# Row sums of the softmax moved from TensorE to GpSimd for 14 of 16 heads, and first-stage statistics issued earlier

### Which function is being tuned?

```python
x = x + layernorm(attention(layernorm(x)))     # 16 heads of 128, causal, 2048 tokens, projections Wq, Wk, Wv, Wo with biases
x = x + layernorm(ffn(layernorm(x)))
# ffn: h = bitlinear(x, w_up); h = square(relu(h)); out = bitlinear(h, w_down)
# bitlinear: activations quantised to 8 bits per row, weights to -1, 0, 1 by w / mean(|w|)
# softmax(scores) = exp(s) / sum over keys of exp(s)
```

### What does the change do?

For heads 0 to 13 GpSimd adds the exponentials of a query block, unit by unit, into a float32 tile of 128x1024 (`acc`, two of them). VectorE adds its two halves and splits the sum into two bf16 parts; TensorE sums these over the partitions with two matmuls per query block. A buffer of exponentials is released by GpSimd too. The reciprocal and the scaling of a block come one unit later, as do some norm matmuls and the stores of the output on GpSimd's queue. The 0/1 tile of the quantiser is written in fp8. In the first stage VectorE's statistics run two tiles further ahead and ScalarE's normalisation one; in the output projection four transposes come one tile later.

```diff
@@ -35,14 +35,15 @@
 WU = 1024
 NWU = 2 * 16 * SLW // WU
 ST_SLOTS = 5 * NU
-TOT_AT = 5 * NU + 3
-QZ_FROM = TOT_AT + 3
+TOT_AT = 5 * NU + 4
+QZ_FROM = TOT_AT + 2
 QZ_SLOTS = 14 * NU - QZ_FROM
 QZ_TAIL = NT
 QZ_MAIN = NWU - QZ_TAIL
+HACC = 14
 Q1_AT = (6, 8, 10, 12)
 Q1_PUT = ((0, 3), (1, 1), (1, 3), (2, 1))
-NORM_AT = (7, 8, 9, 10, 13, 14, 16, 17)
+NORM_AT = (8, 9, 10, 11, 14, 15, 16, 17)
 
 
 def unit_parts(qb, p):
@@ -169,7 +170,11 @@
     sq = [at(f"sq{i}", 178176 + 1024 * i, 512, BF16) for i in range(4)]
     bv_b = at("bv_b", 182272, 512)
     wbuf = [at(f"wbuf{i}", 184320 + 4096 * i, WU) for i in range(4)]
-    wq_n = at("wq_n", 200704, WU, BF16)
+    wq_n = at("wq_n", 200704, WU, F8)
+    acc = [at(f"acc{i}", 147456 + 4096 * i, 1024) for i in range(2)]
+    s_t = at("s_t", 155648, 512)
+    s_hi = at("s_hi", 157696, 512, BF16)
+    s_lo = at("s_lo", 158720, 512, BF16)
     tq = [at(f"tq{i}", 202752 + 1024 * i, WU, F8) for i in range(4)]
 
     xt = [at("xt0", 98304, D), at("xt1", 106496, D), at("xt2", 184320, D), at("xt3", 192512, D)]
@@ -449,6 +457,34 @@
         wv_load(0)
         e.wait_ge(ln1_stats, 10)
         wkq_load(1)
+        def acc_unit(g):
+
+            hd, i = divmod(g, NU)
+            qb, p = UNITS[i]
+            hq = 4 * hd + qb
+            ac = acc[hq % 2]
+            e.wait_ge(exp_done, g + 1)
+            if p >= 2 * qb:
+                e.wait_ge(mask_done, masks_before(hd, i) + 1)
+            if p == 0 and hq >= 2:
+                e.wait_ge(sum_split, hq - 1)
+            if g >= 1:
+                e.wait_ge(acc_done, g)
+            pt = p_t[g % 3]
+            if p == 0 and qb == 0:
+                e.memset(ac[:, 512:640], 0.0)
+                e.tensor_copy(out=ac[:, 0:512], in_=pt[:, 0:512])
+                e.tensor_copy(out=ac[:, 640:1024], in_=pt[:, 512:896]).then_inc(acc_done, 1)
+            elif p == 0:
+                e.tensor_copy(out=ac[:], in_=pt[:]).then_inc(acc_done, 1)
+            elif p < 2 * qb:
+                e.tensor_tensor(out=ac[:], in0=ac[:], in1=pt[:], op=ALU.add).then_inc(acc_done, 1)
+            else:
+                (_, qa, na, oa), (_, qc, nc_, oc) = unit_parts(qb, p)
+                e.tensor_tensor(out=ac[:, qa:qa + na], in0=ac[:, qa:qa + na], in1=pt[:, oa:oa + na], op=ALU.add)
+                e.tensor_tensor(out=ac[:, 512 + qc:512 + qc + nc_], in0=ac[:, 512 + qc:512 + qc + nc_],
+                                in1=pt[:, oc:oc + nc_], op=ALU.add).then_inc(acc_done, 1)
+
         for hd in range(H):
             if hd + 2 < H:
                 wkq_load(hd + 2)
@@ -457,18 +493,27 @@
             if hd == 12:
                 e.wait_ge(v_mm, 4 * NT)
                 e.wait_ge(pv_mm, 12 * NU)
-            for qb in range(4):
+            for i, (qb, p) in enumerate(UNITS):
+                if hd < HACC:
+                    acc_unit(hd * NU + i)
+                if i - 1 not in FIRST or hd + qb == 0:
+                    continue
+                hq = 4 * hd + qb - 1
                 if hd == 14 and qb == 3:
+                    o_store(hq)
+                    wo_load(2, 2)
                     e.wait_ge(q_mm, 4 * H)
                     for k in range(4):
                         wo_load(3, k)
                     e.dma_start(out=bo_b[:], in_=bo_in.partition_broadcast(128)).then_inc(bo_ld, 16)
-                o_store(4 * hd + qb)
-                if 12 <= hd < 15:
-                    wo_load(hd - 12, qb)
-                if hd == H - 1 and qb < 2:
-                    ob_load(qb)
-                    xr_load(qb)
+                    continue
+                o_store(hq)
+                if 48 <= hq < 60:
+                    wo_load((hq - 48) // 4, hq % 4)
+                if hq in (60, 61):
+                    ob_load(hq - 60)
+                    xr_load(hq - 60)
+        o_store(4 * H - 1)
         for i in range(NT):
             if i == 14:
                 for k in range(4, NSL):
@@ -559,7 +604,8 @@
             e.wait_ge(wu_ld[u % 4], 16 * (NWU // 4 + u // 4 + 1))
             if u >= 1:
                 e.wait_ge(qz_done, u)
-            e.tensor_scalar(out=wq_n[:], in0=wbuf[u % 4][:], scalar1=nth_w[:, k:k + 1], scalar2=None, op0=ALU.is_le)
+            e.tensor_scalar(out=wq_n[:], in0=wbuf[u % 4][:], scalar1=nth_w[:, k:k + 1], scalar2=None, op0=ALU.is_le,
+                            saturate=False)
             e.drain()
             if u >= 4:
                 e.wait_ge(qz_spilled[u % 4], 16 * (u // 4))
@@ -578,6 +624,18 @@
             e.tensor_scalar(out=th_w[:], in0=s_w[:], scalar1=0.5, scalar2=None, op0=ALU.mult)
             e.tensor_scalar(out=nth_w[:], in0=s_w[:], scalar1=-0.5, scalar2=None, op0=ALU.mult)
             e.drain().then_inc(th_done, 1)
+
+        def split_sums(hq):
+
+            hd, qb = divmod(hq, 4)
+            e.wait_ge(acc_done, hd * NU + UNITS.index((qb, 2 * qb + 1)) + 1)
+            if hq >= 1:
+                e.wait_ge(sum_mm, hq)
+            e.tensor_tensor(out=s_t[:], in0=acc[hq % 2][:, 0:512], in1=acc[hq % 2][:, 512:1024], op=ALU.add)
+            e.drain()
+            e.tensor_copy(out=s_hi[:], in_=s_t[:])
+            e.drain()
+            e.tensor_tensor(out=s_lo[:], in0=s_t[:], in1=s_hi[:], op=ALU.subtract).then_inc(sum_split, 1)
 
         def o_out(hq):
             hd, qb = divmod(hq, 4)
@@ -593,16 +651,17 @@
             e.drain()
             square(2 * tb + 1, qh[0], tb)
 
-        ln1(0)
+        for i in range(3):
+            ln1(i)
         for i in range(4):
-            ln1(i + 1)
             y1_out(i)
+            ln1(i + 3)
         qk0_out(0)
         for t in range(NT):
             if t + 4 < NT:
                 y1_out(t + 4)
-            if t + 5 < NT:
-                ln1(t + 5)
+            if t + 7 < NT:
+                ln1(t + 7)
             v_out(0, t, BANK[4 + t % 2])
             if t % 4 == 1:
                 for n in range(2):
@@ -615,18 +674,23 @@
             for i, (qb, p) in enumerate(UNITS):
                 g = hd * NU + i
                 hq = 4 * hd + qb
+                if i in FIRST and 1 <= hq <= 4 * HACC:
+                    split_sums(hq - 1)
                 if hd + 1 < H and i - 1 in NORM_AT:
                     n = NORM_AT.index(i - 1)
+                    if n == 3:
+                        hq -= 1
                     norm_reduce(norm_index(hd + 1, n), hd + 1, n, o_bank(hq + 1))
                     if n == 7:
                         cap_of(hd + 1)
+                    hq = 4 * hd + qb
                 if p >= 2 * qb:
                     w = 512 if p == 2 * qb else 256
                     e.wait_ge(exp_done, g + 1)
                     pv = p_t[g % 3][:, 0:2 * w].rearrange("p (a b) -> p a b", b=w)[:, :, 0:128]
                     e.tensor_tensor(out=pv, in0=pv, in1=tri[:].rearrange("p (a b) -> p a b", b=128),
                                     op=ALU.mult).then_inc(mask_done, 1)
-                if i in FIRST and hq >= 1:
+                if i - 1 in FIRST and hq >= 1:
                     o_out(hq - 1)
                 for c in fill_halves(hd, i):
                     if c % 2 == 1 and 8 <= c < 16:
@@ -819,12 +883,17 @@
             e.wait_ge(s_mm, g + 1)
             if g >= 3:
                 e.wait_ge(pv_mm, g - 2)
+                if g - 3 < HACC * NU:
+                    e.wait_ge(acc_done, g - 2)
             e.activation(out=p_t[g % 3][:, 0:w], in_=S2[g % 2][:, 0:w], func=ACT.Exp, bias=negC[:, hd:hd + 1],
                          scale=1.0).then_inc(exp_done, 1)
 
         def reciprocal(hq):
             hd, qb = divmod(hq, 4)
-            e.wait_ge(pv_mm, hd * NU + UNITS.index((qb, 2 * qb + 1)) + 1)
+            if hd < HACC:
+                e.wait_ge(sum_mm, hq + 1)
+            else:
+                e.wait_ge(pv_mm, hd * NU + UNITS.index((qb, 2 * qb + 1)) + 1)
             if hq >= 2:
                 e.wait_ge(o_evac, hq - 1)
             e.activation(out=rcp_t[hq % 2][:], in_=sum_bank(hq), func=ACT.Ln, bias=e35_t[:],
@@ -834,16 +903,17 @@
                          scale=-1.0).then_inc(rec_done, 1)
 
         e.wait_ge(const_done, 1)
-        ln1(0)
+        for i in range(2):
+            ln1(i)
         for i in range(4):
-            ln1(i + 1)
             y1_out(i)
+            ln1(i + 2)
         k_out(0, 0, BANK[6])
         for t in range(NT):
             if t + 4 < NT:
                 y1_out(t + 4)
-            if t + 5 < NT:
-                ln1(t + 5)
+            if t + 6 < NT:
+                ln1(t + 6)
             if t % 4 == 3 and t + 1 < NT:
                 k_out(0, t // 4 + 1, BANK[6])
         neg_cap(0)
@@ -856,10 +926,11 @@
                 for c in fill_halves(hd, i):
                     if c % 2 == 1 and c < 8:
                         k_out(hd + 1, c // 2, PROJ)
-                if i in LAST:
-                    reciprocal(4 * hd + qb)
+                if i in FIRST and g > 0:
+                    reciprocal(4 * hd + qb - 1)
                 if i == 18 and hd < 15:
```

(41 more changed lines are left out.)

### Where does the old version spend its time?

How to read it: one execution, slowest core, us unless ns; L and a number is a source line. 1 busy time by engine, 2 the same in 40 slices (tenths; PEclk the granted TensorE clock), 3 DMA queues, 4 the chain that set the end, 5 groups by cost and what they waited for, 6 DMA issues and landing times.

```text
span 2442.2 us, 32793 instructions; the slowest of 8 cores (2427.6 to 2442.2 us)
## 1 busy us (share of the span) xinstructions
PE 2266.3 (93%) x11266; PEld 1057.0 (43%) x11266; DVE 1310.8 (54%) x2014; ACT 781.2 (32%) x1009; POOL 168.5 (7%) x304
## 2 busy tenths in 40 slices
PE   3789999989999999988999899999999999999998
PEld 2344444434444444433434344454445444544443
DVE  3535666665656666666336876165427433643513
ACT  4423344434444433444542121142014202421221
POOL 0000000000001000000110001000000000000000
PEclk9899999999999999999999999999999999999999
DMA  8427777773547554577456445213522251224221
GB/s 211 138 52 196 209 219 216 207 224 104 153 142 177 162 140 127 143 192 196 88 168 228 168 147 190 84 56 117 191 69 79 95 189 53 87 102 165 79 70 69
DMA packets 101104, 348.19 MB, mean 143 GB/s; under 512 B 11952, under 2 KB 28368, under 8 KB 94160
## 3 DMA queue, kind: packets, MB, share of 16 engines
q1 hardware_dynamic: 64512, 201.36, 25.9%
q0 software_dynamic: 36432, 144.74, 21.9%
HBM read 329.27 MB, written 50.33 MB: 155 GB/s over the span
## 4 chain that ended last, share of the span: by engine, by line
PE 79%; DVE 6%; DMA 4%; issue 4%; ACT 3%; DVEq 3%; ACTq 0%; POOL 0%; SPq 0%; POOLq 0%
PE psB L936 15%; PE psA L1185 13%; PE psA L1166 11%; PE psB L945 7%; PE psB L1166 7%; PE psA L1132 5%; PE psB L1185 5%; PE psB L1040 4%; PE psB L1043 4%; DMA wbuf<-wffl 3%; PE psA L1010 3%; PE psB L1132 2%; PE psT L1104 2%; PE psB L952 1%; DVE stats L513 1%
## 5 line engine op out<-in xcount | busy, mean ns | idle before, releaser
L822 ACT ACTIVATE pt<-psA,negC 128x1024 bf16<-128x1024 f32 (+1 forms) x320 | 313.8, 982 | 461.0 <-PE psA L1010 460.6
L1185 PE MATMUL psA<-wst,q2fm 128*128 128x512 fp8e4 x1536 | 336.6, 379 | 0.0
L1166 PE MATMUL psA<-wst,q1fm 128*128 128x512 fp8e4 x1280 | 280.2, 379 | 0.0
L936 PE MATMUL psB<-y_fm,wk 128*128 128x512 bf16 x1024 | 242.6, 385 | 16.9 <-DVE vg L525 6.7
L945 PE MATMUL psB<-wv,y_fm 128*128 128x512 bf16 x1024 | 247.0, 389 | 4.0 <-DVE qh L530 4.0
L936 PE MATMUL psB<-y_fm,wq 128*128 128x512 bf16 x1024 | 239.7, 382 | 9.2 <-DVE qh L530 5.3
L1185 PEld LDWEIGHTS psA<-wst,q2fm 128*128 128x128 bf16 x1536 | 149.0, 98 | 175.2
L1040 PE MATMUL psB<-pt,ones_bf 128*128 128x512 bf16 (+3 forms) x640 | 171.3, 350 | 41.0 <-DVE pt L627 32.5
L1166 PEld LDWEIGHTS psA<-wst,q1fm 128*128 128x128 bf16 x1280 | 124.9, 98 | 150.2
L554 DVE TENSOR_REDUCE wst_c<-wbuf 128x1 f32<-128x1024 f32 x128 | 153.0, 1211 | 52.3 <-DMA wbuf<-wffl 52.3
L566 DVE SCALAR_TENSOR_TENSOR tq<-wbuf,th_w,wq_n 128x1024 fp8e4<-128x1024 f32 x128 | 164.4, 1284 | 19.4 <-issue 2.0
(11 more groups left out here) (117 smaller groups left out, 2280.4 us busy)
## 6 DMA issues: line engine op xcount, KB each, us to landing
wbuf<-wffl SPq DMA_DIRECT2D x256, 512.0 KB, 4.8
wst<-t_sp POOLq DMA_DIRECT2D x128, 512.0 KB, 4.5
xt<-x SPq DMA_DIRECT2D x16, 1024.0 KB, 11.7
t_sp<-tq SPq DMA_DIRECT2D x128, 128.0 KB, 2.7
xr<-x POOLq DMA_DIRECT2D x16, 1024.0 KB, 6.8
out<-hb SPq DMA_DIRECT2D x16, 1024.0 KB, 4.5
wk<-wkl POOLq DMA_DIRECT2D x16, 512.0 KB, 8.5
wq<-wql POOLq DMA_DIRECT2D x16, 512.0 KB, 11.9
```

The lines of the kernel that those rows point to most:

```text
L822: e.activation(out=p_t[g % 3][:, 0:w], in_=S2[g % 2][:, 0:w], func=ACT.Exp, bias=negC[:, hd:hd + 1], scale=1.0).then_inc(exp_done, 1)
L936: mm = e.matmul(bank, w[:, c * 128:(c + 1) * 128], y1_fm[:, c * S + r * 512:c * S + (r + 1) * 512], start=(c == 0), stop=(c == DC - 1))
L1166: mm = e.matmul(ffn_bank(gu), q1fm[:, c * 512 + t * 128:c * 512 + (t + 1) * 128], wslice(si, c % 8), start=(c == 0), stop=(c == DC - 1))
L1185: mm = e.matmul(ffn_bank(gu), q2fm[c // 16][:, (c % 16) * 512 + t * 128:(c % 16) * 512 + (t + 1) * 128], wslice(si, c % 8), start=(c == 0) ...
```

### What were the times without the change?

| | |
|---|---|
| median of 3 runs | 2442.28 us (2438.32 to 2443.72) |
| profiled execution | 2443.74 us, span of the slowest core 2442.2 us |
| busy in the span: PE / DVE / ACT / POOL | 2266.3 / 1310.8 / 781.2 / 168.5 us |
| 0 to 200 us: PE / DVE / ACT / POOL | 134.3 / 81.9 / 78.7 / 10.9 us, granted PE clock 0.93 |
| 240 to 1180 us (heads): PE / DVE / ACT / POOL | 875.5 / 591.0 / 384.3 / 56.4 us, granted PE clock 0.99 |
| K projections of 12 heads (PE, L936): first and last start | 401.7 and 1186.0 us |
| 1500 to 2442 us (feed-forward): PE | 929.2 of 942 us, granted PE clock 1.00 |

### Did it help?

The edit cost 6.1% of the run time.

The changed kernel is slower: 2587.19 to 2593.16 us, against 2438.32 to 2443.72 us before. The ratio is 1.0607, 95% interval 1.0586 to 1.0629. Executions in which one die or both took over 1% longer at a lower clock are left out throughout, and medians are therefore not used.

What follows compares the result with a forecast made beforehand. The prediction took TensorE to bound the attention stage: 2442 us before, less 79 for matmuls, plus 22 for new waits, less 7 for earlier statistics, gives 2378 us, range 2345 to 2490.

Steps and rivals of the forecast that it cites:

- GpSimd keeps up, so it costs little.: Attention stage: the sums cost GpSimd about 36 us a head against some 59 us available, so it keeps up on average.
- the strongest way to slower: Heads with quantising: GpSimd and VectorE exclude each other at SBUF, 75 us a head against 65, about 2500 us; slower 0.32.
- TensorE bounds the heads, so 79 us of matmuls come off the end.: Attention stage: TensorE busy 875.5 of 940 us; 103 us of row sums leave, 24 us return, net 79 us less.
- The closing sums cost 22 us.: Attention stage: TensorE's waits for closing sums and for exponentials with unread buffers cost 0.4 us per block, 56 blocks, 22 us.
- Statistics further ahead recover 7 us.: First stage: of TensorE's 57.3 us of waits for normalised tiles, statistics further ahead recover perhaps 7 us.

### Why was the prediction wrong?

I forecast 2378 us, faster, with 2345 to 2490 us as the range; the kernel takes about 2589 us, beyond the range and on the other side.

**Main cause.** GpSimd's additions read SBUF while VectorE runs operations with two inputs there, and the two exclude each other for the length of an operation. VectorE's quantising operation over 128x1024 rose from 1284 to 1677 ns, its squares of Q from 425 to 1097 ns; masks and norm maxima came late, and TensorE waited for them: 120 us for the norm maxima and 61 for the masks, where it had been 10 and 30. With GpSimd's sums cut to 8 columns, all else in place, the heads (from the first to the last head's cap, the value that its exponentials subtract) fell from 1243.4 to 1073.7 us on core 0: 170 us. In reverse, the same additions put into the kernel before, with nothing waiting for them, made it 4.5% slower, about 110 us. It is the reading that does it: with GpSimd about as busy but only writing constants, the quantising operation was back at 1285 ns and the kernel at 2436 us.

**"GpSimd keeps up, so it costs little."** This step failed. The sizes were near: a full add takes 2.12 to 2.14 us when not held up, against my estimate of twice 1.28, and all of GpSimd's arithmetic about 38 us a head against my 36. Whether an engine keeps up says nothing of what it does to its neighbour. I named exactly this as the strongest way to slower, priced it at 2500 us and gave slower 0.32. Even that price was too low: I charged the exclusion only to the heads with quantising, as time added to GpSimd's. But VectorE also has masks, squares and sums with two inputs in the heads that only reduce weights. 20 exponentials make a head; 44 of them started in 170 us there, 77 us a head, where the kernel before took 71 (42 in 150). With quantising it was 39 to 40 in 170, 85 to 87 us a head.

**"TensorE bounds the heads, so 79 us of matmuls come off the end."** This step failed too: none of the 79 us came off. In the changed kernel TensorE was busy as long as before in the heads (960 against 961 us), because its granted clock was 0.93 instead of 0.99 while it stood idle for 284 us instead of 72. I had put the clock at nothing. Even without GpSimd's sums the premise was weak, at a TensorE busy 93% of that stretch. The kernel before with 91 us of row-sum matmuls left out was only 37 us faster in the heads, 1033.7 to 996.6. Of the other 54 us, 34 were idle time, about 23 of it in waits for VectorE and 8 for ScalarE, and 20 were slower matmuls at a clock of 0.98 instead of 0.99. By the same proportion some 32 us (79 x 37 / 91, an estimate) were there to win.

**"The closing sums cost 22 us."** Too small. Three operations of 684, 428 and 692 ns per block, 101 us of VectorE in all, cost 40 us when GpSimd does not hold them up (heads on core 0: 1073.7 us with them, 1033.6 with them cut to 8 columns). Held up by GpSimd they took 184 us of VectorE's time, and cutting them in the changed kernel gave 71 us between the slowest cores, 81 on core 0. The remaining 32 us or so of the possible gain were gone even with both engines' new work cut to 8 columns. About 11 of them, one wait of TensorE, came with that experiment's own edit, a memset and drain behind which GpSimd stood still for 16.7 us. The rest lies in the new order, in its longer chain per block (GpSimd, VectorE, TensorE, ScalarE) or in what the short operations still cost. No run separates these; the cause of that part stays open.

**"Statistics further ahead recover 7 us."** Right in kind, six times too small: the first head starts 41 us earlier, and the kernel before with that order alone takes 2401 us. I counted only a small part of TensorE's 57.3 us of waits for normalised tiles as avoidable; in the changed kernel 28.8 us of them are left, 21.2 us of it the first:

```profile
PE psT L1032 <- ACT y1t L856: 28.8, 4, 21.2
```

The clock gave about 14 us more: up to the first head TensorE was busy 121 us before and 106 to 108 us in the kernels with the new order, for the same work. From 60 to 120 us it had been busy 14.0 to 15.5 of each 20 us, at a granted clock of 0.81 to 0.93; afterwards it was busy 19.8 to 19.9 of each 20 us, at 1.00. That clock has the two levels 1.2 and 2.4 GHz, so 0.81 is a mix of both.

**Not forecast: the end.** From the last head's cap to the end the changed kernel takes 1200 us, before 1225. All kernels with the four transposes of the output projection one tile later show 1200, those without 1224 to 1226 (the kernel before with only the first stage changed: 2392.9 - 1166.9 = 1226.0). Before, TensorE waited 20.7 us there for the quantised tiles that it transposes, and its clock was 0.94 in part; after, neither is seen. No run changed this alone.

The ledger of the heads, all on core 0: 1031.7 us before; +170 us from GpSimd's arithmetic, +40 from VectorE's new work when nothing holds it up, and 2 left over, since nothing of the 79 us of matmuls was kept; 1243.4 us after. How the 210 divide depends on the order: with VectorE's work cut first it gives 81 us and GpSimd's 129, as each makes the other dearer. Between the slowest cores of the profiled executions the heads lost 209.7 us, and -41.0 + 209.7 - 25.3 = +143.4 us is the whole.

### What carries over to other kernels?

Before moving work to GpSimd, list what VectorE runs in that stretch: each operation with two inputs in SBUF pays for GpSimd's reads, and single-input ones like the comparison and the cast here pay for its writes too; it shows wherever TensorE later waits for VectorE. That an engine is 93% busy is a weak premise for taking saved work off the end: leave the matmuls out in a throwaway kernel first and see what their absence is worth. When TensorE is made to wait, read its granted clock as well: here it took back the whole saving. Bundled changes are best timed apart: the new first stage alone is worth 41 us, and 210 us were lost in the heads behind it.

### What did the runs show of the hardware?

- GpSimd takes 2.12 to 2.14 us (shortest and median) for an add over 128x1024 in float32 with a bf16 input, 1.04 us for a copy from bf16 to float32, 0.95 us for writing a constant of that size. The page "GPSIMD Engine Reference" of the Trainium skill, section 3.1, has 4497 ns for an add of 2048 float32 columns. Half of that, 2.25 us, is an estimate for 1024 columns; it is 5% above the trace's 2138 ns.
- The exclusion goes by whole operations, not by the size of VectorE's: cut to 8 columns, an addition took 788 ns on average beside GpSimd's adds and 168 without them. It works on GpSimd too: its full adds took 2117 ns at the shortest, 2272 on average and 3145 at the longest.
- GpSimd's writes alone left VectorE's operations with two inputs as they were (1285 ns) but slowed the comparison (748 to 978 ns) and the cast (428 to 570 ns).
- The comparison takes 748 ns with an fp8 result and 746 to 747 with a bf16 one: the narrower tile of this change brought nothing.
- TensorE's granted clock over the heads was 0.99 before, where it stood idle for 72 us, and 0.93 after, where it stood idle for 284; it was busy as long as before with 79 us of matmuls fewer.
